# A decoder block pair on one core: first inputs issued ahead of the zero writes, and second-layer self attention without a key projection

## Chip, cores and metric

One core of a Trainium2 chip runs the whole kernel. The metric is the device time of one execution in microseconds. A change of about 1% is the least that a measurement of this kernel tells from none.

## What is computed

The input is `x`, 32 sequences of 64 tokens of width 128, and a context of the same shape. Two decoder layers follow each other, each of three sublayers, and each sublayer ends in `x = layernorm(x + f(x))`:

- Layer 0: self attention with one head (`softmax(q k^T / sqrt(128)) v`, q, k and v with a bias), cross attention to the context with 16 heads of 8, and a mixture of 64 experts with the best 6 per token and at most 64 tokens per expert, beside a shared expert.
- Layer 1: self attention with one head and without any bias, cross attention with 16 heads, and a block of attention with relative positions and a mixture of 32 experts with the best 4.

The part that the second edit touches is, in the reference:

```
q = einsum('bse,fe->bsf', x, Wq)
k = einsum('bse,fe->bsf', x, Wk)
v = einsum('bse,fe->bsf', x, Wv)
scores = einsum('bqf,bkf->bqk', q, k) / sqrt(128)
attn = softmax(scores); out = einsum('bqk,bkf->bqf', attn, v)
```

`q k^T` is `x Wq^T Wk x^T`, so with M = Wq^T Wk the scores are `(x M) x^T`.

## The kernel before, in words

The 2048 tokens are 16 tiles of 128. A group is 4 tiles (512 tokens, 8 sequences), and there are `GROUPS` = 4 groups. Within a group two streams of 2 tiles each are advanced in turn by `alternate`, on TensorE, ScalarE and VectorE alike: each engine's program is a generator per stream, and a `yield` hands over to the other stream. All matmuls of the model are in float32, which TensorE runs as two passes, so one matmul of the source is two in the trace.

**Stage A** (`pe_first`, `act_first`, `dve_first`): for each group self attention (`pe_self` with S0), cross attention (`pe_cross` with X0) and the router. It ends with VectorE filling `tab` (line 977 onward, after waiting for `tab_free`), and GpSimd scattering rows of `tab` to the HBM table `taken_rows`. That table (4096 rows of 201 floats) and `made_rows` (12288 rows of 128 floats) have to be zero before. **Stage B**: experts over 8 chunks. **Stage C** (`pe_second`, `act_second`, `dve_second`): layer 1, self attention with S1, cross attention with X1, relative attention with R1; from group 1 on it runs beside the second mixture of experts of the group before (`pe_moe`, `act_moe`, `dve_moe`; lines 540 and 546 on TensorE, 725 on ScalarE, 1060 on VectorE). In stage A and in stage C's group 0 filler matmuls (line 523) take the place of the experts.

**The order at the start.** SyncE issues ten transfers of constants (line 1143), each raising `w_in`; it waits for `zero_ready`, which VectorE raises after clearing `yrows` (line 1086); then it issues the zero writes out of `yrows`: two for the first 192 columns of `taken_rows`, four for `made_rows` (line 1152), and one for the last 9 columns of `taken_rows` (line 1154). Only then comes the loop over groups with the group's transposed inputs `xT` (line 1160), its inputs `x` (1161) and two copies of its context (1164). All of these are on SyncE's one queue. From group 1 on `xT` and `x` wait for `in_used` (raised by VectorE's residual add of self attention) and the context for `xr_done` (the end of the group before). GpSimd waits for all zero writes before it raises `tab_free` for group 0.

TensorE waits for all ten constants, multiplies `rp` (line 559), waits for ScalarE's eight copies into `pexp` (line 741) and for VectorE's `setup` (raised at line 1091 after the `bkey` products), and enters the loop of stage A.

**Self attention** (`pe_self`, `act_self`, `dve_self`): TensorE makes q (line 326), k (327) and v (329); ScalarE copies q to `qT` (627 for S0, 629 for S1), VectorE copies k to `kT` (845 for S0, 847 for S1) and v (850, 852); the scores (line 338) read `qT` and `kT`.

Of the kernel before, what the change touches and what calls it, by code (L numbers as in the profile page):

```python
# [23 lines left out]
P = 128  # L24
# [70 lines left out]
def decoder(nc, io):  # L95
    ctx = ExitStack()
    with ctx:
# [224 lines left out]
        def pe_self(pe, L, u, s, src):  # L322
            a, b, c, d = banks(s)
            tl, tk = mine(s)

            mm(bank(a)[:, 0:SW], wm[L.key + "q"], src[:, tk], start=True, stop=True).then_inc(L("q_mm"), 1)
            mm(bank(b)[:, 0:SW], wm[L.key + "k"], src[:, tk], start=True, stop=True).then_inc(L("k_mm"), 1)
            for t in range(ST):
                last = mm(tiles(c)[:, t, :], src[:, SW * s + t * P:SW * s + (t + 1) * P], wm[L.key + "v"], start=True, stop=True)
            last.then_inc(L("v_mm"), 1)  # L330
            yield

            once(pe, L("q_ready"), u, s)
            once(pe, L("k_ready"), u, s)
            for t in range(ST):
                for j in range(2):
                    cols = slice(SW * s + (2 * t + j) * SEQ, SW * s + (2 * t + j + 1) * SEQ)
                    last = mm(PS[64 * j:64 * j + 64, a, t * SEQ:(t + 1) * SEQ], qT[:, cols], kT[:, cols], start=True, stop=True)
            last.then_inc(L("s_mm"), 1)
            yield  # L340
            once(pe, L("pd_ready"), u, s, per=2)
            for t in range(ST):
                last = nc.tensor.transpose(tiles(b)[:, t, :], pd[:, ST * s + t, :], ident)
            last.then_inc(L("pT_mm"), 1)
            yield
            once(pe, L("pT_ready"), u, s)
            once(pe, L("v_ready"), u, s)
            for t in range(ST):
                last = mm(tiles(c)[:, t, :], pdT[:, ST * s + t, :], v[:, ST * s + t, :], start=True, stop=True)
            last.then_inc(L("o_mm"), 1)  # L350
            yield
# [101 lines left out]
        def pe_first(pe, g, s):  # L453
# [13 lines left out]

            once(pe, sem("xT_ready"), 2 * g + 1, s)
# [85 lines left out]
        def _(pe):  # L554
# [4 lines left out]
            mm(PS[:, 0, 0:REL], wm["rp"], co["pe"][:, 0:REL], start=True, stop=True).then_inc(sem("rp_mm"), 1)  # L559
            pe.wait_ge(sem("pexp_ready"), HH)  # L560
# [279 lines left out]
        def dve_self(d, ch, L, u, s, src):  # L840
            ba, bb, bcc, bd = banks(s)
            tl, tk = mine(s)
            once(d, L("k_mm"), u, s)
            if L.key + "k" in bc:
                V.tensor_scalar(kT[:, tk], bank(bb)[:, 0:SW], bc[L.key + "k"], None, ALU.add).then_inc(L("k_ready"), 1)
            else:
                V.tensor_copy(kT[:, tk], bank(bb)[:, 0:SW]).then_inc(L("k_ready"), 1)
# [222 lines left out]
        def _(d):  # L1070
# [18 lines left out]
            V.tensor_copy(rbase[:], co["rbase"])  # L1089
            for n in KCOLS:  # L1090
                last = V.tensor_scalar(bk[n], co["head"], bc[n + "k"], None, ALU.mult)
# [41 lines left out]
        def _(sp):  # L1133

            sp.sem_inc(sem("out_done"), 16)
            n = 0
            for dst, src in ((W[:], io["mats"]), (bcol[:], io["bcol"]), (cst[:], io["cst"]),
                             (gate_w[:], io["gate_w"]), (ws1[:], io["ws1"]), (ws3[:], io["ws3"]), (ws2[:], io["ws2"]),
                             (sel_w[:], io["sel_w"]),
                             (brow[:].rearrange("p n d -> p (n d)"),  # L1140
                              io["brow"].rearrange("n d -> (n d)").partition_broadcast(P)),
                             (gate_b[:], io["gate_b"].partition_broadcast(P))):
                sp.dma_start(dst, src).then_inc(sem("w_in"), 16)
                n += 1
            assert n == N_WLOAD

            sp.wait_ge(sem("zero_ready"), 1)
            for n, v in ((2, taken_rows[0:SLOTS, 0:3 * D // 2].rearrange("(c p n) w -> c p n w", c=2, p=P)),
                         (GROUPS, made_rows.rearrange("(c p n) w -> c p n w", c=GROUPS, p=P))):
                for c in range(n):  # L1150
                    w = v.shape[-1]
                    sp.dma_start(v[c], yrows[:].rearrange("p n d -> p (n d)")[:, 0:v.shape[2] * w].rearrange("p (n w) -> p n w", w=w))\
                      .then_inc(sem("zeroed"), 16)
            sp.dma_start(taken_rows[:, 3 * D // 2:row].rearrange("(p n) w -> p n w", p=P),
                         yrows[:].rearrange("p n d -> p (n d)")[:, 0:(SLOTS // P) * (row - 3 * D // 2)]
                         .rearrange("p (n w) -> p n w", n=SLOTS // P)).then_inc(sem("zeroed"), 16)
            with sp.Fori(0, GROUPS) as g:

                sp.wait_ge(sem("in_used"), g * 2 + 2)
                sp.dma_start(xTl, io["xT"][:, bass.ds(g * GW, GW)]).then_inc(sem("xT_in"), 16)  # L1160
                sp.dma_start(xl, x_in[:, bass.ds(g * GT, GT), :]).then_inc(sem("x_in"), 16)
                sp.wait_ge(R0("xr_done"), g * 2 + 2)
                for j in range(2):
                    sp.dma_start(ctx2[:, :, j, :], io["ctxT"][:, bass.ds(g * GW, GW)].rearrange("p (b k) -> p b k", b=GB))\
                      .then_inc(sem("ctx_in"), 16)
# [30 lines left out]
            for g in range(GROUPS):  # L1196
# [7 lines left out]
                for j in range(2):  # L1204
                    sp.dma_start(ctx2[:, :, j, :], io["ctxT"][:, g * GW:(g + 1) * GW].rearrange("p (b k) -> p b k", b=GB))\
                      .then_inc(sem("ctx_in"), 16)
# [73 lines left out]
N_WLOAD = 10  # L1280
# [62 lines left out]
```

## Time and profile before

| | us |
|---|---|
| median of the runs | 1132.3 |
| fastest and slowest run | 1126.39, 1133.49 |
| the profiled execution | 1120.44 |
| its span, first to last instruction | 1118.6 |

The profiled execution is a run of its own, beside the three. The span is what the rows of the trace lie in; its execution's time is 1.8 us longer. In the rows, times are in us from the start of the span. A mean or a tile's name in a row is over all instructions of that line.

### The profile page before, as it was taken

To read this page: it belongs to the slowest core of one execution; us is meant where nothing else is said; L and a number is where in the kernel's file an instruction comes from. 1 tells how busy PE (TensorE), PEld (TensorE's weight loads), DVE (VectorE), ACT (ScalarE), POOL (GpSimd) and SP (SyncE) were. 2 spreads that over 40 slices of the span, in tenths; PEclk is the share of its full clock that TensorE was granted. 3 is DMA by queue.
4 is the path that set the end of the run, shared out by engine and by line. 5 is a ranking of instruction groups with operands and counts; after the bars stand their busy time and mean duration, and the time that the engine had idled before them with its cause. 6 is when DMAs were issued, how large, how long until landed. Compare 5 with 4: busy or idle time off the path is not lost.

```text
span 1118.6 us, 16792 instructions
## 1 busy us (share of the span) xinstructions
PE 799.2 (71%) x5862; PEld 530.0 (47%) x5906; DVE 625.7 (56%) x1903; ACT 373.2 (33%) x722; POOL 169.1 (15%) x196
## 2 busy tenths in 40 slices
PE   0277787877747657676679687678697478697797
PEld 0145455454516524424456535455545355454575
DVE  1055645565502245455757577657568656658666
ACT  1043432425203314442235343126253125263232
POOL 0000624336173610000000000000000000000000
PEclk9999998999978979898889897689898589899699
DMA  9800101000038360071000072000054000033000
GB/s 257 211 20 1 50 1 38 1 20 1 2 102 235 102 226 1 1 259 42 0 1 2 0 229 82 2 1 1 1 184 119 9 1 1 1 112 114 10 1 10
DMA packets 50975, 68.50 MB, mean 61 GB/s; under 512 B 28444, under 2 KB 41370, under 8 KB 50011
## 3 DMA queue, kind: packets, MB, share of 16 engines
q1 hardware_dynamic: 43163, 65.79, 19.5%
q0 software_dynamic: 5632, 0.77, 0.5%
q10 hardware_dynamic: 2112, 1.05, 0.3%
q8 instruction: 41, 0.67, 0.3%
q14 instruction: 27, 0.22, 0.1%
HBM read 39.56 MB, written 39.26 MB: 70 GB/s over the span
## 4 chain that ended last, share of the span: by engine, by line
PE 51%; DVE 25%; issue 8%; ACT 5%; POOL 4%; DMA 4%; SPq 1%; DVEq 0%; POOLq 0%; ACTq 0%
PE PS L546 10%; PE PS L540 9%; PE PS L523 7%; DVE mx L927 4%; DVE work L928 4%; PE PS L422 3%; PE PS L407 3%; DVE acc L1060 3%; DVE work L925 3%; DMA land<-in_xT 3%; PE PS L387 2%; POOL rstd L1235 2%; PE PS L416 2%; PE PS L319 2%; ACT work L664 2%
## 5 line engine op out<-in xcount | busy, mean ns | idle before, releaser
L1060 DVE SCALAR_TENSOR_TENSOR acc<-PS,gate,acc 128x128 f32<-128x128 f32 x512 | 144.0, 344 | 131.8 <-PE PS L546 131.7
L546 PEld LDWEIGHTS PS<-late,land 128*128 128x128 f32 x1024 | 145.7, 209 | 106.1 <-issue 105.6
L546 PE MATMUL PS<-late,land 128*128 128x128 f32 x1024 | 149.4, 294 | 30.4 <-DVE acc L1060 30.3
L1235 POOL TENSOR_TENSOR rstd<-ve,half 128x2 f32<-128x2 f32 x64 | 43.9, 702 | 828.8 <-DVE ve L827 828.8
L523 PE MATMUL PS<-warm_b,ones_b 128*128 128x512 bf16 x476 | 148.1, 411 | 27.0 <-DMA yrows<-made_rows 17.4
L540 PE MATMUL PS<-xT,late 128*128 128x512 f32 x256 | 152.7, 683 | 18.8 <-ACT land L725 13.6
L725 ACT ACTIVATE land<-PS 128x512 f32<-128x512 f32 x128 | 77.0, 601 | 129.8 <-PE PS L540 129.4
L1242 POOL DMA_INDIRECT taken_rows<-tab,dest x96 | 93.9, 978 | 88.8 <-DVE dest L1000 61.1
L664 ACT ACTIVATE work<-work 128x1024 f32<-128x1024 f32 x48 | 51.1, 1064 | 140.6 <-DVE work L928 140.6
L416 PE MATMUL PS<-cst,work 128*128 128x128 f32 x384 | 55.4, 291 | 39.0 <-ACT work L664 39.0
L620 ACT ACTIVATE xT<-PS 128x256 f32<-128x256 f32 x48 | 18.5, 385 | 193.0 <-PE PS L319 193.0
L523 PEld LDWEIGHTS PS<-warm_b,ones_b 128*128 128x128 bf16 x520 | 50.2, 105 | 62.7 <-issue 45.2
L416 PEld LDWEIGHTS PS<-cst,work 128*128 128x128 f32 x384 | 44.7, 148 | 52.3 <-ACT work L664 51.1
L422 PEld LDWEIGHTS PS<-vexp,work 128*64 128x64 f32 x1536 | 53.0, 149 | 26.3 <-issue 22.0
L407 PE MATMUL PS<-work,qT 64*64 64x512 f32 x384 | 53.7, 613 | 12.3 <-issue 12.3
L540 PEld LDWEIGHTS PS<-xT,late 128*128 128x128 f32 x256 | 42.6, 208 | 41.0 <-ACT land L725 26.0
L650 ACT ACTIVATE work<-PS,bkey,cst 128x256 f32<-128x256 f32 x128 | 59.6, 605 | 4.2 <-PE PS L363 4.2
L422 PE MATMUL PS<-vexp,work 128*64 128x18 f32 x1536 | 57.2, 220 | 0.0
L319 PE MATMUL PS<-cst,x 128*128 128x128 f32 x64 | 16.9, 357 | 54.9 <-DVE x L833 54.9
L927 DVE TENSOR_REDUCE mx<-PS 128x16 f32<-128x1024 f32 x32 | 39.1, 1223 | 24.3 <-PE PS L407 24.3
L671 ACT ACTIVATE work<-PS 128x512 f32<-128x512 f32 x96 | 50.1, 597 | 1.2 <-PE PS L416 1.0
L387 PE MATMUL PS<-pexp,qT 64*64 64x508 f32 x256 | 45.7, 602 | 6.4 <-ACT big L659 6.4
(174 smaller groups left out, 1084.8 us busy)
## 6 DMA issues: line engine op xcount, KB each, us to landing
relbuf<-big SPq DMA_DIRECT2D x16, 1016.0 KB, 4.6
work<-in_w SPq DMA_DIRECT2D x24, 352.0 KB, 5.1
big<-relbuf SPq DMA_DIRECT2D x32, 256.0 KB, 4.2
made_rows<-yrows SPq DMA_DIRECT2D x4, 1536.0 KB, 18.4
yrows<-made_rows SPq DMA_DIRECT2D x8, 768.0 KB, 7.4
ctx<-in_ctxT SPq DMA_DIRECT2D x16, 256.0 KB, 7.5
late<-taken_rows SPq DMA_DIRECT2D x8, 402.0 KB, 6.8
taken_rows<-yrows SPq DMA_DIRECT2D x2, 1536.0 KB, 15.1
```

The costliest lines, as they stand in the source:

```text
L387: last = mm(PS[64 * j:64 * j + 64, rel_bank(a, m), 0:4 * REL], qT[rows, seq_cols(s, t, j)], pexp[rows, 4 * (r // 2):4 * (r // 2) + 4, :], ...
L407: last = mm(PS[64 * j:64 * j + 64, a + f, :], qT[rows, seq_cols(s, t, j)], kexp[rows, s, :, 2 * t + j, :], start=True, stop=True)
L416: last = nc.tensor.transpose(bank(a + half)[:, n * P:(n + 1) * P], ss[:, ST * s + t, hp * P:(hp + 1) * P], ident)
L422: last = mm(PS[64 * j:64 * j + 64, c, hp * VW:(hp + 1) * VW], pT[:, s, hp, 64 * j:64 * j + 64], vexp[:, SB * s + 2 * t + j, hp, :], start= ...
L523: mm(bank(bk), ones_b[:], warm_b[:], start=True, stop=True)
L540: mm(bank(hidden[e % n]), keys[:, e, :], xT2[:], start=True, stop=True).then_inc(F1("he_mm"), 1)
L546: last = mm(PS[:, output[(e - 1) % n], t * D:(t + 1) * D], he[:, (e - 1) % 2, t * P:(t + 1) * P], values[:, e - 1, :], start=True, stop=True)
L664: act(ss[:, ST * s + t, :], ss[:, ST * s + t, :], ACT.Exp, scale=HEAD_SCALE).then_inc(L("p_ready"), 1)
L725: act(he[:, e % 2, :], bank(hidden[e % n]), ACT.Relu).then_inc(F1("he_ready"), 1)
L927: ch(V.tensor_reduce(m, sp, AX.X, ALU.max))
L1060: last = V.scalar_tensor_tensor(acc[:, t, :], PS[:, output[(e - 1) % n], t * D:(t + 1) * D], gate[:, t, e - 1:e], acc[:, t, :], ALU.mult, ...
L1242: G.indirect_dma_start(taken_rows, bass.IndirectOffsetOnAxis(dest[:, GT * g + t, k:k + 1], 0), tab[:, t, :], None, bounds_check=SLOTS - 1, ...
```

## The change

SyncE now issues only four transfers of constants first (`W`, `bcol`, `cst`, `brow`); then the inputs and the context of group 0; then the six other constants, which raise a semaphore of their own, `late_in`, for which TensorE waits ahead of the router. The zero writes come behind these and cover each partition's stretch of `taken_rows` and `made_rows` in pieces of up to 3072 floats: 3 and 4 writes, again seven in all. The loop over groups 1 to 3 is unrolled. In stage C's self attention the k matmul and its copy are gone. M is made once on chip: the host hands over Wq and Wk untransposed, TensorE multiplies them behind `rp`, and VectorE writes the product over `wm["s1q"]` before it raises `setup`. The scores read `xT` as keys.

```
@@ -324,18 +324,21 @@
             tl, tk = mine(s)
 
             mm(bank(a)[:, 0:SW], wm[L.key + "q"], src[:, tk], start=True, stop=True).then_inc(L("q_mm"), 1)
-            mm(bank(b)[:, 0:SW], wm[L.key + "k"], src[:, tk], start=True, stop=True).then_inc(L("k_mm"), 1)
+            if L.key == "s0":
+                mm(bank(b)[:, 0:SW], wm["s0k"], src[:, tk], start=True, stop=True).then_inc(L("k_mm"), 1)
             for t in range(ST):
                 last = mm(tiles(c)[:, t, :], src[:, SW * s + t * P:SW * s + (t + 1) * P], wm[L.key + "v"], start=True, stop=True)
             last.then_inc(L("v_mm"), 1)
             yield
 
             once(pe, L("q_ready"), u, s)
-            once(pe, L("k_ready"), u, s)
+            if L.key == "s0":
+                once(pe, L("k_ready"), u, s)
+            keys_in = kT if L.key == "s0" else src
             for t in range(ST):
                 for j in range(2):
                     cols = slice(SW * s + (2 * t + j) * SEQ, SW * s + (2 * t + j + 1) * SEQ)
-                    last = mm(PS[64 * j:64 * j + 64, a, t * SEQ:(t + 1) * SEQ], qT[:, cols], kT[:, cols], start=True, stop=True)
+                    last = mm(PS[64 * j:64 * j + 64, a, t * SEQ:(t + 1) * SEQ], qT[:, cols], keys_in[:, cols], start=True, stop=True)
             last.then_inc(L("s_mm"), 1)
             yield
             once(pe, L("pd_ready"), u, s, per=2)
@@ -465,6 +468,7 @@
             pe_xT(pe, (X0("ln_ready"), g), s, x, 2 * g + 1, c)
             yield
 
+            pe.wait_ge(sem("late_in"), 16 * N_WLATE)
             once(pe, sem("xT_ready"), 2 * g + 1, s)
             for t in range(ST):
                 last = mm(tiles(a, E0)[:, t, :], xT[:, SW * s + t * P:SW * s + (t + 1) * P], gate_w[:], start=True, stop=True)
@@ -557,6 +561,7 @@
 
             pe.wait_ge(sem("w_in"), 16 * N_WLOAD)
             mm(PS[:, 0, 0:REL], wm["rp"], co["pe"][:, 0:REL], start=True, stop=True).then_inc(sem("rp_mm"), 1)
+            mm(PS[:, 1, 0:D], wm["s1q"], wm["s1k"], start=True, stop=True).then_inc(sem("qk_mm"), 1)
             pe.wait_ge(sem("pexp_ready"), HH)
             pe.wait_ge(sem("setup"), 1)
             with pe.Fori(0, GROUPS) as g:
@@ -840,11 +845,9 @@
         def dve_self(d, ch, L, u, s, src):
             ba, bb, bcc, bd = banks(s)
             tl, tk = mine(s)
-            once(d, L("k_mm"), u, s)
-            if L.key + "k" in bc:
-                V.tensor_scalar(kT[:, tk], bank(bb)[:, 0:SW], bc[L.key + "k"], None, ALU.add).then_inc(L("k_ready"), 1)
-            else:
-                V.tensor_copy(kT[:, tk], bank(bb)[:, 0:SW]).then_inc(L("k_ready"), 1)
+            if L.key == "s0":
+                once(d, L("k_mm"), u, s)
+                V.tensor_scalar(kT[:, tk], bank(bb)[:, 0:SW], bc["s0k"], None, ALU.add).then_inc(L("k_ready"), 1)
             once(d, L("v_mm"), u, s)
             if L.key + "v" in br:
                 V.tensor_tensor(v[:, tl, :], tiles(bcc), bcast(br[L.key + "v"], 1, ST), ALU.add).then_inc(L("v_ready"), 1)
@@ -1087,6 +1090,8 @@
             d.wait_ge(sem("w_in"), 16 * N_WLOAD)
             V.tensor_copy(tri_b[:], co["tri"])
             V.tensor_copy(rbase[:], co["rbase"])
+            d.wait_ge(sem("qk_mm"), 1)
+            V.tensor_copy(wm["s1q"], PS[:, 1, 0:D])
             for n in KCOLS:
                 last = V.tensor_scalar(bk[n], co["head"], bc[n + "k"], None, ALU.mult)
             last.then_inc(sem("setup"), 1)
@@ -1133,36 +1138,39 @@
         def _(sp):
 
             sp.sem_inc(sem("out_done"), 16)
-            n = 0
             for dst, src in ((W[:], io["mats"]), (bcol[:], io["bcol"]), (cst[:], io["cst"]),
-                             (gate_w[:], io["gate_w"]), (ws1[:], io["ws1"]), (ws3[:], io["ws3"]), (ws2[:], io["ws2"]),
-                             (sel_w[:], io["sel_w"]),
                              (brow[:].rearrange("p n d -> p (n d)"),
-                              io["brow"].rearrange("n d -> (n d)").partition_broadcast(P)),
-                             (gate_b[:], io["gate_b"].partition_broadcast(P))):
+                              io["brow"].rearrange("n d -> (n d)").partition_broadcast(P))):
                 sp.dma_start(dst, src).then_inc(sem("w_in"), 16)
-                n += 1
-            assert n == N_WLOAD
+
+            def inputs(g):
+                sp.dma_start(xTl, io["xT"][:, g * GW:(g + 1) * GW]).then_inc(sem("xT_in"), 16)
+                sp.dma_start(xl, x_in[:, g * GT:(g + 1) * GT, :]).then_inc(sem("x_in"), 16)
+
+            def context(g):
+                for j in range(2):
+                    sp.dma_start(ctx2[:, :, j, :], io["ctxT"][:, g * GW:(g + 1) * GW].rearrange("p (b k) -> p b k", b=GB))\
+                      .then_inc(sem("ctx_in"), 16)
+
+            inputs(0)
+            context(0)
+            for dst, src in ((gate_w[:], io["gate_w"]), (ws1[:], io["ws1"]), (ws3[:], io["ws3"]), (ws2[:], io["ws2"]),
+                             (sel_w[:], io["sel_w"]), (gate_b[:], io["gate_b"].partition_broadcast(P))):
+                sp.dma_start(dst, src).then_inc(sem("late_in"), 16)
 
             sp.wait_ge(sem("zero_ready"), 1)
-            for n, v in ((2, taken_rows[0:SLOTS, 0:3 * D // 2].rearrange("(c p n) w -> c p n w", c=2, p=P)),
-                         (GROUPS, made_rows.rearrange("(c p n) w -> c p n w", c=GROUPS, p=P))):
-                for c in range(n):
-                    w = v.shape[-1]
-                    sp.dma_start(v[c], yrows[:].rearrange("p n d -> p (n d)")[:, 0:v.shape[2] * w].rearrange("p (n w) -> p n w", w=w))\
-                      .then_inc(sem("zeroed"), 16)
-            sp.dma_start(taken_rows[:, 3 * D // 2:row].rearrange("(p n) w -> p n w", p=P),
-                         yrows[:].rearrange("p n d -> p (n d)")[:, 0:(SLOTS // P) * (row - 3 * D // 2)]
-                         .rearrange("p (n w) -> p n w", n=SLOTS // P)).then_inc(sem("zeroed"), 16)
-            with sp.Fori(0, GROUPS) as g:
+            zeros = yrows[:].rearrange("p n d -> p (n d)")
+            for buf in (taken_rows, made_rows):
+                flat = buf.rearrange("(p n) w -> p (n w)", p=P)
+                for at in range(0, flat.shape[1], GT * TOP0 * D):
+                    n = min(GT * TOP0 * D, flat.shape[1] - at)
+                    sp.dma_start(flat[:, at:at + n], zeros[:, 0:n]).then_inc(sem("zeroed"), 16)
+            for g in range(1, GROUPS):
 
                 sp.wait_ge(sem("in_used"), g * 2 + 2)
-                sp.dma_start(xTl, io["xT"][:, bass.ds(g * GW, GW)]).then_inc(sem("xT_in"), 16)
-                sp.dma_start(xl, x_in[:, bass.ds(g * GT, GT), :]).then_inc(sem("x_in"), 16)
+                inputs(g)
                 sp.wait_ge(R0("xr_done"), g * 2 + 2)
-                for j in range(2):
-                    sp.dma_start(ctx2[:, :, j, :], io["ctxT"][:, bass.ds(g * GW, GW)].rearrange("p (b k) -> p b k", b=GB))\
-                      .then_inc(sem("ctx_in"), 16)
+                context(g)
 
             sp.wait_ge(R0("xr_done"), 2 * GROUPS + 2)
 
@@ -1201,9 +1209,7 @@
                     sp.dma_start(yrows[:, mine_k, :], made_v[:, (g * GT + ST * s) * TOP0:(g * GT + ST * (s + 1)) * TOP0, :])\
                       .then_inc(sem(f"y_in{s}"), 16)
                 sp.wait_ge(R1("v_ready"), g * 8 + 4 * GROUPS)
-                for j in range(2):
-                    sp.dma_start(ctx2[:, :, j, :], io["ctxT"][:, g * GW:(g + 1) * GW].rearrange("p (b k) -> p b k", b=GB))\
-                      .then_inc(sem("ctx_in"), 16)
+                context(g)
                 if not g:
                     sp.wait_ge(sem("y_used"), 4)
                     sp.dma_start(keys, io["keys"]).then_inc(sem("kv_in"), 16)
@@ -1277,7 +1283,8 @@
                 norm(n + i)
 
 
-N_WLOAD = 10
+N_WLOAD = 4
+N_WLATE = 6
 WARM_TURNS = 38
 LATE_WARM_TURNS = 60
 NEAR = 13, 18, 23
@@ -1314,7 +1321,7 @@
         for n in "qkvo":
             m[f"x{i}{n}"] = a[f"L{i}_xattn_W{n}"].T
     for n in "qkv":
-        m["s1" + n] = a[f"L1_attn_W{n}"].T
+        m["s1" + n] = a[f"L1_attn_W{n}"].T if n == "v" else a[f"L1_attn_W{n}"]
     for n in "qkvpo":
         m["r" + n] = a[f"L1_ffn_w{n}"]
     rows = {"s0v": bq[2], "x0v": a["L0_xattn_bv"], "x0o": a["L0_xattn_bo"], "x1v": a["L1_xattn_bv"], "x1o": a["L1_xattn_bo"],
```

## Rows read from the trace of the kernel before

**Rows 1.** The page: span, slices of TensorE and the DMA engines, the chain by engine.

```profile
span 1118.6 us, 16792 instructions
...
PE   0277787877747657676679687678697478697797
...
DMA  9800101000038360071000072000054000033000
...
PE 51%; DVE 25%; issue 8%; ACT 5%; POOL 4%; DMA 4%; SPq 1%; DVEq 0%; POOLq 0%; ACTq 0%
```

**Rows 2.** The chain of waits, first 50 us: start, us, what.

```profile
20.47 28.99 DMA land<-in_xT
```

**Rows 3.** DMA of 60 to 70 us: queues, issues with KB each and us to landing.

```profile
q8 instruction: 1, 0.02, 0.6%
...
land<-in_xT SPq DMA_DIRECT2D x1, 256.0 KB, 3.5
```

**Rows 4.** Timeline, first 50 us: start, us, engine, line, op.

```profile
10.71 0.80 PE L559 MATMUL PS<-cst,W 128*128 128x127 f32 x2 [10.71 <-DMA gate_b<-in_gate_b]
...
11.54 2.16 ACT L741 ACTIVATE pexp<-PS,cst 128x127 f32<-128x127 f32 x8 [9.45 <-PE PS L559]
13.72 1.28 ACT L627 ACT_TABLE_LOAD   x1
...
49.59 1.22 PE L326 MATMUL PS<-land,W 128*128 128x256 f32 x2 [38.09 <-DMA land<-in_xT]
```

**Rows 5.** DMA issues of the first 60 us, KB each, median us to landing.

```profile
made_rows<-yrows SPq DMA_DIRECT2D x4, 1536.0 KB, 18.4
...
W<-in_mats SPq DMA_DIRECT2D x1, 1216.0 KB
```

**Rows 6.** DMA packets and MB of 0 to 8 us, then of 0 to 9.

```profile
DMA packets 1157, 2.05 MB, mean 257 GB/s; under 512 B 507, under 2 KB 979, under 8 KB 1029
...
DMA packets 1306, 2.41 MB, mean 267 GB/s; under 512 B 569, under 2 KB 1057, under 8 KB 1178
```

**Rows 7.** Groups by line: the k matmul and its copy in stage C.

```profile
L327 PE MATMUL PS<-xT,W 128*128 128x256 f32 x16 | 4.8, 379 | 0.0
...
L847 DVE COPY kT<-PS 128x256 f32<-128x256 f32 x8 | 3.3, 418 | 4.7 <-PE PS L327 4.7
```

**Rows 8.** Timeline of group 0 and the start of group 1.

```profile
66.01 0.59 PE L363 MATMUL PS<-ctx,W 128*128 128x256 f32 x2
...
104.58 0.29 DVE L977 COPY tab<-x 128x256 f32<-128x256 f32 x1
...
113.27 0.70 PE L326 MATMUL PS<-land,W 128*128 128x256 f32 x2
```

**Rows 9.** Windows in the zero writes; columns as in rows 10, last is GB/s.

```profile
18.00:24.00 6.00, 0.00 (x0) 0.00 (x0) 0.00 (x0) 0.00 (x0) 0.00 (x0) 1.00 1.15 213
24.00:38.00 14.00, 0.00 (x0) 0.00 (x0) 0.00 (x0) 0.00 (x0) 0.00 (x0) 1.00 1.01 412
38.00:48.00 10.00, 0.00 (x0) 0.00 (x0) 0.00 (x0) 0.00 (x0) 0.00 (x0) 1.00 1.05 78
```

**Rows 10.** Windows of group 0 and of 405 to 411, with their header.

```profile
core 0: us, PE busy (x) PEld busy (x) DVE busy (x) ACT busy (x) POOL busy (x), PEclk, DMA share, GB/s
49.00:113.00 64.00, 49.31 (x404) 32.19 (x410) 35.90 (x124) 24.29 (x46) 2.73 (x4) 1.00 0.07 18
...
405.00:411.00 6.00, 6.00 (x22) 2.43 (x21) 4.05 (x17) 0.00 (x0) 1.40 (x2) 0.75 0.72 257
```

**Rows 11.** The chain in stage C, group 0: start, us, what.

```profile
412.69 0.43 PE PS L326 x2
413.12 0.43 PE PS L327 x2
```

**Rows 12.** The chain in stage C, group 1: start, us, what.

```profile
549.01 0.43 PE PS L327 x2
...
557.76 1.13 DVE acc L1060 x4
```

## The prediction

> **What bounds the kernel now.** I read the page first: a span of 1118.6 us, cut into 40 slices of 28 us, and in the first two TensorE does almost nothing (tenths 0 and 2) although the DMA engines are at 9 and 8 [rows 1]. So I read the chain of waits over the first 50 us [rows 2]. It runs through VectorE's clearing of `yrows`, then through SyncE's queue issuing the zero writes (lines 1152 and 1154), and at 20.47 it comes to one transfer, the first group's transposed inputs, which holds it for 28.99 us. For the next group the same 256 KB took 3.5 us on an empty queue [rows 3]. It takes 29 us because it is issued behind 9.6 MB of zeros on the same queue. TensorE's first matmul of group 0 starts at 49.59, and 38.09 us of idle time before it are put down to that transfer [rows 4]. Nothing else was missing: the constants had landed at 10.7, ScalarE had made `pexp` by 13.70 and had loaded its next table by 15.0 [rows 4].
>
> From there the work is a chain alternating between TensorE, VectorE and ScalarE to the end: half of the chain of the page is TensorE, a quarter VectorE [rows 1]. So a microsecond off the front moves everything behind it, unless something behind it is not ready earlier too.
>
> **Part one: inputs ahead of the zeros.** What must now be there before group 0 starts: the four constant transfers (W 1216 KB [rows 5]; by their shapes brow 576 KB, 9 rows of 128 for each partition, cst 249 and bcol 3: 2.09 MB), xT and x (256 KB, 0.26 MB each). Let T be the time at which TensorE sees the four. Before, it saw ten (2.45 MB with the six late ones' 344 KB) at 10.7 [rows 4], and the queue had moved 2.05 MB by 8 and 2.41 MB by 9 [rows 6]: the semaphore came 1.6 us after as many bytes had gone. 2.09 MB were gone at 8.1, so T is 8.1 + 1.6 = 9.7; it is not under 8.1, and not over 10.7, the value with all ten.
>
> From T the start of group 0 hangs on the same things as before: `rp` matmul and eight `pexp` copies (10.7 to 13.70, so T + 3.0) before TensorE enters the loop. The added work at this place is hidden under these copies: a second 128-column matmul, which costs at most the 0.80 of the first pair, one VectorE copy of 128x128 out of PSUM (under the 0.42 of the 128x256 one of line 847), and the two `bkey` products of 8 columns (under 0.2 each, half of that) [rows 4, 7]. `setup` is then raised at T + 0.8 + 0.8 + 0.4 + 0.4 = T + 2.4, 0.6 us before the copies end. If that cover fails (the copies faster, or the matmul slower) the cost is the difference, under 1 us. ScalarE's table load ends at T + 4.3, and group 0's first q is finished 1.22 us after its start [rows 4], so at T + 4.2: a stall of 0.1 at most.
>
> The inputs: SyncE issues the four constants in about 0.4 us each from 0.81, so xT and x are issued by about 3.3. Counted as bytes, 2.61 MB have gone at 9.6, plus the same 1.6 makes 11.2, before T + 3.0 = 12.7. The start moves from 49.59 to 12.7: **-36.9 us**. Ends: T of 8.1 gives -38.5, T of 10.7 gives -35.9.
>
> Each step that moved: the two ctx transfers now follow x; ctx is first wanted 16 us after the group starts (66.01 [rows 8]), now at 29. Six late constants follow, 0.36 MB; TensorE waits for them (`late_in`) ahead of the router, which stands shortly before line 977's copies, 55 us after the start (104.58 [rows 8]); behind this wait stand the router's matmuls and all that the stream does after, but by then these constants have long landed. Then the zeros. Ahead of them are 3.5 MB, gone by about 12.1 at 0.36 MB per us [rows 6]. The zeros are 9.58 MB. Three kinds of them show in the rates of before: pieces of 768 B at 213 GB/s, rows of 12 KB at 412, and the 36-byte tails of the table (4096 rows) at 78 GB/s [rows 9]. The new form writes each partition's stretch whole, up to 12 KB, which is the middle kind: 9.58 MB at 412 GB/s is 23 us, so the end is near 35. GpSimd waits for it before `tab_free`, VectorE waits for that at line 977's copies, behind which its whole in-order queue of group 0 stands. These copies ran at 104.58 [rows 8], now 104.6 - 36.9 = 67.7. There are 32 us to spare. Group 1's xT and x wait for `in_used` and for the queue, so they land by about 40, wanted at 113.3 - 36.9 = 76. The unrolled loop on SyncE only adds instructions there; SyncE has the time.
>
> What is new is that 9.6 MB of writes run beside group 0's first 24 us, where before the queues were nearly empty (18 GB/s from 49 to 113 [rows 10]). In the run of before an engine computed beside a full queue at 405 to 411: TensorE's matmuls filled 6.00 of 6 us at 257 GB/s [rows 10]. So I take 0 for data. For code, two instruction blocks, one on each of two queues, were fetched in 60 to 70 [rows 3], which falls at 23 to 33 now, among the zeros. Cost between 0 (fetched ahead) and one full backlog, the 18.4 us from issue to landing of a zero write [rows 5]; I take 0, nearest to the 405 to 411 row, where nothing stalled. The Trainium skill, DMA: Bandwidth & Descriptors, section Queues, rings and completion order, says that a DMA engine goes round robin between queues packet by packet, so that a fetch on its own queue passes the backlog; by that the cost is that of a few packets, about my 0. By Runtime: NRT & Kernel Launch, section Instruction fetch mechanics, a taken branch out of the pages held forces a fetch before anything goes on; that would be where a price appears. No row of before shows either.
>
> TensorE's granted clock was 1.00 over group 0, in which it was busy for 49.3 of 64 us [rows 10]. A tenth less clock there would cost at most 4.9 us; I take nothing, since the rows show nothing lower in this stage. The 37 us of waiting that go held no computing, so I move all of the rest by a constant.
>
> **Part two: no key projection in stage C.** Gone per stream and group: the two passes of the k matmul and a VectorE copy `kT`, 0.42 [rows 7]. In group 0 of stage C the chain is TensorE alone through this place: q 0.43, k 0.43, then v, for each of two streams, and the scores' matmuls start behind them [rows 11]. In the groups beside the mixture of experts it is the same, with expert matmuls between [rows 12]. VectorE's copy is not on the chain: TensorE, still at the v matmuls, comes to the scores later than it ends. So 0.43 for each of 2 streams in 4 groups: 8 x 0.43 = **-3.4 us**. Ends: 0, if what follows (VectorE's accumulation, line 1060, next on the chain at 557.76) sets the pace anyway, and 8 x (0.43 + 0.42) = -6.8 if VectorE's copy counts too. The scores now read `xT` in place of `kT`, same shape, same cost; `xT` is rewritten only behind the scores.
>
> **Sum.** The profiled execution took 1120.44 us, 1.8 over its span. 1120.4 - 36.9 - 3.4 = 1080.1. The runs shown have a median of 1132.3, 11.9 above the profiled one; a constant shift carries over: 1132.3 - 40.3 = **1092.0 us**. Terms alone give 1132.3 - 45.3 = 1087 to 1132.3 - 35.9 = 1096.4. The runs of before scatter by -5.9 and +1.2 about their median.
>
> **The rivals.**
> (a) Group 0 slowed by the zeros, through code fetches or the memory ports. For it: the overlap is new. Against: the 405 to 411 row. Price up to 18.4: 1092 + 3 to 18, so 1095 to 1110; middle 1103.
> (b) The start is gained less, since the first inputs arrive late: with small packets (x 512 B, ctx 256 B) among them the queue slows to 213 GB/s [rows 9]. Then xT, x and ctx (1.05 MB) take 4.9 us behind T of 10.7, start at 15.6: 2.9 more, 1095. It stays within the range.
> (c) Slower than before: the new zero writes are cut into small packets. If all 9.58 MB went at the tails' 78 GB/s they would take 123 us from 12, to 135; `tab_free`, and VectorE with it, would wait from 67.7 to 135, +67: 1092 + 67 = 1159. It decides against the change once the zeros end over 40 us behind 67.7, at 108, a rate under 100 GB/s. Against: these stretches are as long as those that went at 412.
> (d) The change doesn't do what it says in part two: nothing gained in stage C because VectorE sets the pace: 1095.4.
> (e) Same as before within 1%: (a) at its worst, twice over: 1121 or more.
>
> **How the numbers follow.** The forecast as it stands, with (b) and (d) that differ from it by 3: 0.83. (a) 0.13. (c) 0.02. (e) 0.02. A measurement tells about 1% of this kernel, 11 us, from no change. Faster by over 1% is the forecast and (a), 0.96; within 1% 0.02; slower by over 1% 0.02. The range: 1087 to 1096 of the terms, widened below by 5 for the scatter of the runs and above to (a)'s first part: 1082 to 1101.
>
> **What would show it.** Right: first matmul of group 0 at 11.2 to 13.7 and its idle time ended by ScalarE's `pexp`, not by a DMA; `rp`'s pair at 8.1 to 10.7; zero writes that end near 35 and no wait on `tab_free`, the first line 977 near 67.7; group 0's stretch 63 to 65 long; 16 k matmuls at line 327's successor in place of 32 and no `kT` copy in stage C; a stage C shorter by 3 to 4 us. Wrong: a start after 16, idle time ended by DMA; gaps put down to "issue" in the first 24 us of group 0; line 977 behind a wait; stage C of unchanged length, or longer through a lower granted clock.

## The result, and the profile after

| | before | after |
|---|---|---|
| median of the runs, us | 1130.24 (4 runs) | 1089.92 (4 runs) |
| fastest and slowest | 1126.39, 1133.49 | 1086.61, 1091.29 |
| the profiled execution | 1120.44 | 1089.28 |
| its span | 1118.6 | 1087.5 |

The ratio is 0.964, with a 95% interval of 0.9599 to 0.9682: 40.3 us between the medians. The forecast was 1092.0 us, a gain of 40.3 on the median known then. That the two gains agree to a tenth is luck: the median of before had moved by 2.1 us with its fourth run, and the interval alone is 9 us wide.

The page of the changed kernel, its span and the slices of TensorE and of the DMA engines (the counterpart of [rows 1]):

```profile
span 1087.5 us, 16710 instructions
...
PE   4877787877477476785786985679687678697897
...
DMA  9401010000374500530000260000081000032000
```

TensorE is now at 4 and 8 tenths in the first two slices, where it was at 0 and 2, and the DMA engines are at 9 and 4 (9 and 8 before): the zeros now lie beside group 0 and are over sooner.

The timeline of the start (counterpart of [rows 4]):

```profile
8.62 0.79 PE L563 MATMUL PS<-cst,W 128*128 128x127 f32 x2 [8.62 <-DMA brow<-in_brow]
...
9.21 0.64 PE L564 MATMUL PS<-W 128*128 128x128 f32 x2
9.45 2.16 ACT L746 ACTIVATE pexp<-PS,cst 128x127 f32<-128x127 f32 x8 [7.38 <-PE PS L563]
9.88 0.29 DVE L1094 COPY W<-PS 128x128 f32<-128x128 f32 x1 [0.98 <-PE PS L564]
10.09 0.35 DVE L1096 TENSOR_SCALAR bkey<-cst,bcol 128x8 f32<-128x8 f32 x2
...
11.95 1.22 PE L326 MATMUL PS<-land,W 128*128 128x256 f32 x2 [2.11 <-ACT pexp L746]
```

The reader is to see three things. TensorE sees its four constant transfers at 8.62, not at 10.7. The added product (line 564) is done and copied at 10.17, and `bkey` at 10.44, over a microsecond before `pexp` ends at 11.61. And the idle time ahead of group 0's first matmul at 11.95 is put down to ScalarE's `pexp`, no longer to a DMA. The start moved by 37.6 us, against the 36.9 forecast.

The windows of the zero writes, on whose last column, GB/s, the argument rests (counterpart of [rows 9]), and the first copy into `tab`:

```profile
core 0: us, PE busy (x) PEld busy (x) DVE busy (x) ACT busy (x) POOL busy (x), PEclk, DMA share, GB/s
...
20.00:30.00 10.00, 6.74 (x40) 4.83 (x42) 5.02 (x22) 2.82 (x7) 1.36 (x2) 1.00 1.01 422
...
34.00:36.00 2.00, 1.04 (x10) 0.11 (x2) 1.40 (x2) 2.00 (x5) 0.00 (x0) 1.00 1.05 412
36.00:38.00 2.00, 1.63 (x10) 0.35 (x10) 1.69 (x2) 1.03 (x2) 0.00 (x0) 1.00 0.81 241
```

```profile
66.64 0.30 DVE L980 COPY tab<-x 128x256 f32<-128x256 f32 x1
```

The writes run at 412 to 422 GB/s and thin out before 38 (35 was forecast); VectorE comes to `tab` at 66.64 without idle time before it (67.7 was forecast). The chain of waits in group 0 of stage C (counterpart of [rows 11]) has lost both of its k pieces:

```profile
377.97 0.43 PE PS L326 x2
378.40 0.45 PE PS L330 x4
378.85 0.43 PE PS L527 x2
379.28 0.43 PE PS L326 x2
379.71 0.44 PE PS L330 x4
380.20 0.38 PE PS L527
380.58 0.38 PE PS L341 x8
```

So each place looks as forecast. But the two profiled executions lie 31.2 us apart, not 40.3. The marks of the two traces show where this went: the start of group 0 is 37.6 us earlier, stage B's first work (339.98 before, 305.30 after) 34.7, and group 1's first reduction in stage C (535.48 and 506.72) 28.8; after that the distance grows to 31.2. Of the 8.9 us lost, 5.9 go in group 0 of stage C. From its first reduction to the next group's it takes 135.1 us before (400.37 to 535.48) and 141.0 after (365.68 to 506.72). Whether the change did that was the question of some of the runs.

### The profile page after: what moved, and what is told of

It reads as the page before. It is cut to its first block, busy times and chain, and to the rows that moved or that the text cites. A ratio compares the mean times of both kernels' runs of the same rounds, so it can differ in the third digit from the quotient of the medians.

```text
span 1087.5 us, 16710 instructions
## 1 busy us (share of the span) xinstructions
PE 809.4 (74%) x5848; PEld 535.5 (49%) x5892; DVE 622.6 (57%) x1896; ACT 373.3 (34%) x722; POOL 169.0 (16%) x196
## 4 chain that ended last, share of the span: by engine, by line
PE 53%; DVE 26%; issue 8%; ACT 5%; POOL 4%; DMA 3%; DVEq 0%; SPq 0%; POOLq 0%; ACTq 0%
PE PS L550 10%; PE PS L544 9%; PE PS L527 7%; DVE mx L930 4%; DVE work L931 4%; PE PS L425 3%; DVE acc L1063 3%; PE PS L410 3%; DVE work L928 3%; PE PS L419 2%; PE PS L390 2%; POOL rstd L1241 2%; PE PS L319 2%; PE PS L370 2%; ACT work L669 2%
## 5 line engine op out<-in xcount | busy, mean ns | idle before, releaser
L527 PE MATMUL PS<-warm_b,ones_b 128*128 128x512 bf16 x476 | 152.0, 419 | 27.7 <-DMA yrows<-made_rows 17.5
L425 PEld LDWEIGHTS PS<-vexp,work 128*64 128x64 f32 x1536 | 55.2, 154 | 28.1 <-issue 24.0
L425 PE MATMUL PS<-vexp,work 128*64 128x18 f32 x1536 | 59.5, 224 | 0.0
```

The lines of the kernel that those rows point to most:

```text
L425: last = mm(PS[64 * j:64 * j + 64, c, hp * VW:(hp + 1) * VW], pT[:, s, hp, 64 * j:64 * j + 64], vexp[:, SB * s + 2 * t + j, hp, :], start= ...
L527: mm(bank(bk), ones_b[:], warm_b[:], start=True, stop=True)
```

## The experiments

Ratios are to the kernel before, in the same rounds on the same chip; 0.001 is 1.1 us.

| kernel | ratio | 95% interval | median, us |
|---|---|---|---|
| changed kernel again | 0.9634 | 0.9596 to 0.9671 | 1091.0 |
| part one alone | 0.9655 | 0.9623 to 0.9687 | 1094.7 |
| part two alone | 0.9989 | 0.9969 to 1.0008 | 1132.1 |
| zeros cut as before | 0.9613 | 0.9581 to 0.9644 | 1091.9 |
| k matmul back, unread | 0.9682 | 0.9659 to 0.9704 | 1094.4 |
| part one, k matmul three times | 0.9773 | 0.9746 to 0.9801 | 1105.4 |
| zeros doubled | 0.9589 | 0.9550 to 0.9628 | 1084.8 |
| zeros tripled | 0.9795 | 0.9762 to 0.9828 | 1106.8 |
| earlier start | 0.9622 | 0.9593 to 0.9650 | 1087.6 |
| kernel before again | 0.9995 | 0.9972 to 1.0019 | 1131.8 |

**Do the parts add?** Part one alone restores the k matmul and its copy in stage C:

```
-            if L.key == "s0":
-                mm(bank(b)[:, 0:SW], wm["s0k"], src[:, tk], ...)
+            mm(bank(b)[:, 0:SW], wm[L.key + "k"], src[:, tk], ...)
...
-            mm(PS[:, 1, 0:D], wm["s1q"], wm["s1k"], ...)
```

> Part one alone: the new order of SyncE's transfers and the whole-row zero writes; stage C's self attention keeps its k matmul and copy. Theory (the two parts add, 37 and 3.4 us): group 0 starts near 12, the median is 37 us under the kernel before and 3.4 over the changed kernel in the same rounds (ratio to before near 0.967). Rival P (the key projection was worth nothing, its gain is lost to a lower granted clock): equal to the changed kernel within 1 us. Rival Q (part two is worth more than its matmuls, up to 6.8 us): 7 us over the changed kernel.

Part two alone puts the opposite edit on the kernel before.

> Part two alone on the kernel before: product of the query and key matrices made once, no k matmul and no copy in stage C; the inputs still come behind the zeros. Theory: 3.4 us under the kernel before (ratio 0.997). Rival P: equal to it (1.000), or over it if the added product and wait delay the start, which would show as a later first matmul than 49.6. Rival Q: 7 us under (0.994).

> The changed kernel as it is, for the comparison in the same rounds and for a second trace. Theory (the trace of before fell on a favourable granted clock, 0.894, and that of after on a usual one): ratio near 0.964 again, start of group 0 at 12, and the span lies where its clock puts it: each 0.01 of granted clock is some 3 to 5 us. Rival R (the change itself lowers the granted clock in stage C, which costs the 9 us by which the two traces differ less than the medians): the clock of this trace is at or under 0.875 while traces of the kernels with the inputs behind the zeros stay near 0.894.

Part one gives nearly everything, 0.9655. What part two adds is 2.4 us by one pair (0.9655 and 0.9634) and 1.2 by the other (1.0000 and 0.9989); both fit 3.4, and neither interval excludes 0. So whole runs do not tell rival P (part two worth nothing) from 3.4. In these traces the start of group 0 was 11.7 for part one alone and 53.0 for part two alone. The latter is later than the 49.6 of the first trace of before, but the added product is not seen in it: its 41.34 us of idle time are ended by the landing of xT, and the unchanged kernel's second trace, below, starts at 52.64.

**The k matmul by dose.** Times of whole runs are too coarse for 3.4 us, so I also read the place itself: the time from a group's first q matmul (line 326) to the transposes of its probabilities, which wait for the scores (line 343 in the kernel before).

> The changed kernel with a matmul of the k matmul's size put back (times the value matrix), whose result nothing reads; no copy on VectorE and no wait. Theory (the gain of part two is TensorE's 0.43 us per stream and nothing of VectorE's 0.42): equal to part one alone, 3.4 us over the changed kernel. Rival Q (VectorE's copy counts): between the two or equal to the changed kernel.

```
             if L.key == "s0":
                 mm(bank(b)[:, 0:SW], wm["s0k"], ...).then_inc(L("k_mm"), 1)
+            else:
+                mm(bank(b)[:, 0:SW], wm["s1v"], src[:, tk], start=True, stop=True)
```

> Part one alone with stage C's k matmul done three times in place of once: a dose of the suspected cost upwards. Theory (each k matmul of 0.43 us lies on the chain, 8 of them per dose): 2 doses give 6.9 us over part one alone, 10 over the changed kernel. Rival P (the matmul lies beside VectorE's work and costs nothing): equal to part one alone within 2 us.

```
+            if L.key == "s1":
+                for again in range(2):
+                    mm(bank(b)[:, 0:SW], wm["s1k"], src[:, tk], start=True, stop=True)
             mm(bank(b)[:, 0:SW], wm[L.key + "k"], ...).then_inc(L("k_mm"), 1)
```

| kernel | stage C, group 0, us | group 1, us |
|---|---|---|
| before | 6.69 | 11.55 |
| part one alone | 6.69 | 11.56 |
| k matmul back, unread | 6.69 | 11.55 |
| changed kernel | 5.83 | 10.69 |
| part two alone | 5.83 | 10.69 |
| k matmul three times | 8.42 | 13.28 |

Without the matmul it is 0.86 us less, twice 0.43; with two doses more it is 1.73 more. VectorE's copy is worth nothing: the unread matmul alone brings the whole 0.86 back. The chain in group 1 of part one alone, of the changed kernel, and of the threefold kernel (start, us, what) shows it piece by piece:

```profile
521.57 0.43 PE PS L326 x2
522.01 0.43 PE PS L327 x2
522.44 0.44 PE PS L329 x4
522.88 0.86 PE PS L541 x2
```

```profile
520.21 0.43 PE PS L326 x2
520.64 0.45 PE PS L330 x4
521.08 0.86 PE PS L544 x2
```

```profile
528.66 0.43 PE PS L326 x2
529.09 0.86 PE PS L329 x4
529.96 0.43 PE PS L330 x2
530.39 0.44 PE PS L332 x4
```

Line 327 of the first is missing in the second, and stands in the third as 329 and 330 with three times its length. So the step of the mechanism is shown: the matmul lies on the chain, VectorE's copy does not, and rival Q falls. From stage C's first reduction to the end, the traces with one k matmul took 724.6 (before again), 724.8 (part one alone) and 724.4 us (unread), and six without it 718.1 to 721.8, in the middle 721.6: 3.0 less. The two traces with a favourable group 0, told of below, differ by 3.6: 718.3 with it (before) and 714.6 without (zeros doubled).

But these 3.0 us are not 4 times 0.86. Behind group 0 the gain at the place is whole in some traces only: in six of the seven without the matmul the granted clock fell to its lower level at the place in one or two groups, and the stretch took 10.79 to 11.57 there; in the four with one k matmul it never did (after the change, groups 2 and 3 took 11.57 and 11.31 in the first trace, 10.68 and 10.69 in the second). And what is gained at a place is not kept as it is. The times from one group's first reduction to the next one's (the last: to the end):

| us | group 0 | group 1 | group 2 | group 3 |
|---|---|---|---|---|
| before again | 140.8 | 174.7 | 174.4 | 234.7 |
| part one alone | 140.9 | 174.9 | 174.6 | 234.5 |
| k matmul back, unread | 140.7 | 174.7 | 174.3 | 234.7 |
| changed kernel, first trace | 141.0 | 172.2 | 174.6 | 233.9 |
| changed kernel again | 140.8 | 172.2 | 173.1 | 232.0 |
| part two alone | 140.8 | 172.3 | 176.1 | 232.3 |
| zeros cut as before | 140.7 | 172.2 | 174.7 | 233.9 |

In group 0 nothing of the 0.86 is left, in group 1 the gain is 2.5, and behind it the traces without the matmul scatter. Group 0 shows where it goes, in the stretch that begins 24.4 us behind the first reduction, in the second trace of before and in that of the changed kernel (columns as above):

```profile
428.70:432.10 3.40, 2.55 (x15) 1.98 (x16) 1.31 (x5) 1.30 (x4) 0.83 (x2) 1.00 0.01 2
```

```profile
392.20:395.60 3.40, 3.35 (x10) 2.31 (x11) 0.60 (x2) 0.77 (x2) 0.03 (x1) 0.51 0.00 0
```

The granted clock is 1.00 in the one and 0.51 in the other. Behind it ScalarE's first activation of cross attention (`work<-PS,bkey,cst`) starts 27.2 us after the first reduction with the k matmul and 28.0 without it: ahead by 0.9, then behind by 0.75. All seven traces without the matmul have this stretch at the lower clock. Of the four with it, the first trace of before has it too and the other three do not (the threefold kernel has one 3 us later), so the matmul's absence alone does not decide it; what does stays open. This is the loss that rival P named. In group 0 it takes all of the gain; over stage C 3.0 us remain.

The whole runs of the threefold kernel overshoot: 0.0118 over part one alone is 13 us where 6.9 were expected. The spans are 14.2 apart. 2.9 of that is stage A's group 0 (59.71 us from its start to `tab`, against 56.83), where the two programs are the same; the mean granted clock was 0.91 over it, against 0.97. In stage C it is 10.4 us from the first reduction to the end in place of 6.9, 3.5 too many, and it is not shown whether the dose or the clock makes them.

**Does the form of the zero writes matter, or their place?** The old code of the writes, put behind the first inputs:

> The changed kernel with the zero writes cut as before (768-byte pieces, 12 KB rows, 36-byte tails), but still behind the first inputs. Theory (only the order matters, the form of the writes is hidden): the zeros take about 38 us from 12 to 50, line 977's counterpart still runs at 67 without a wait, and the time equals the changed kernel's within 1 us. Rival S (small packets beside group 0 slow its work or the landing of its context): 2 us or more over the changed kernel, seen in group 0's length over 63.7 us.

```profile
core 0: us, PE busy (x) PEld busy (x) DVE busy (x) ACT busy (x) POOL busy (x), PEclk, DMA share, GB/s
30.00:40.00 10.00, 8.77 (x52) 5.34 (x51) 4.90 (x8) 7.78 (x17) 0.00 (x0) 0.93 1.01 341
40.00:50.00 10.00, 8.22 (x105) 4.57 (x103) 6.59 (x10) 4.88 (x7) 0.00 (x0) 1.00 1.21 304
50.00:54.00 4.00, 2.86 (x29) 2.19 (x27) 2.45 (x4) 2.18 (x5) 0.00 (x0) 1.00 0.77 20
```

Windows of that kernel, last column GB/s: the small tails are done after 50, where the whole rows were done before 38. The copies into `tab` still ran without a wait, at 69.71, and the ratio, 0.9613, is the changed kernel's within the intervals. Only the order counts; the new form is worth nothing at this length. Group 0 was longer, 57.7 us to `tab` in place of 54.7, which is rival S's sign, though the whole time shows nothing of its price. The packets need not be the reason: part two alone, with a nearly empty queue beside most of group 0, took 58.0. Both traces have a stretch of group 0 at the lower granted clock (0.51 from 28.0 to 31.4, and 0.50 from 69.4 to 72.8), and the changed kernel's second trace, with whole rows, has one too and took 56.9.

**How much cover do the zeros have, and what do they cost beside group 0?** Spare tables are zeroed ahead of the real ones:

```
-            for buf in (taken_rows, made_rows):
+            for buf in (*spare, taken_rows, made_rows):
```

> The changed kernel with 19.2 MB more of zero writes, to two spare copies of the tables, ahead of the real ones, and GpSimd waits for all. Theory (the zeros are hidden until they pass the first copies into tab, at 66.6): 28.7 MB at 412 GB/s from 12 end at 82, VectorE waits for tab_free from 66.6 to 82, and the time is 15 to 17 us over the changed kernel's, with group 0 up to that wait as long as before. Rival V (writes beside group 0 slow its engines or its code fetches): more than 17 us, part of it as a longer stretch from 12 to the wait.

> The changed kernel with 9.6 MB more of zero writes to spare copies ahead of the real ones. Theory (hidden until they pass 66.6): 19.2 MB at the rate of zeros_x3, which ended 28.7 MB at 85, end near 61, so there is no wait for tab_free and the time equals the changed kernel's within 1.5 us. Rival V (writes beside group 0 cost by themselves): half of the 15 us of zeros_x3, 7 us over the changed kernel.

The tripled kernel, first copy into `tab`, and windows of its group 0 and of the wait:

```profile
85.09 0.30 DVE L982 COPY tab<-x 128x256 f32<-128x256 f32 x1 [18.15 <-POOLq L1267]
```

```profile
core 0: us, PE busy (x) PEld busy (x) DVE busy (x) ACT busy (x) POOL busy (x), PEclk, DMA share, GB/s
12.20:68.00 55.80, 44.38 (x365) 28.90 (x372) 28.46 (x80) 23.16 (x45) 2.73 (x4) 1.00 1.00 413
...
76.00:84.00 8.00, 0.00 (x0) 0.00 (x0) 0.00 (x0) 0.00 (x0) 0.00 (x0) 0.50 0.98 376
84.00:88.00 4.00, 0.00 (x0) 0.00 (x0) 2.75 (x20) 0.00 (x0) 0.00 (x0) 0.50 0.15 46
```

Idle time of 18.15 us, ended by GpSimd's `tab_free`, at the copies where rival (c) of the prediction put its wait. The ratio is 0.0161 over the changed kernel in its own rounds: 18 us, against 15 to 17 expected. The doubled kernel, windows at the end of its zeros, and its first copy into `tab`:

```profile
56.00:60.00 4.00, 2.52 (x17) 1.70 (x15) 2.22 (x12) 0.49 (x2) 0.15 (x1) 1.00 0.94 361
60.00:64.00 4.00, 2.77 (x10) 1.82 (x10) 1.20 (x4) 0.77 (x2) 1.21 (x2) 0.58 0.49 152
```

```profile
68.67 0.30 DVE L982 COPY tab<-x 128x256 f32<-128x256 f32 x1
```

Its writes are over before 64, nothing waits, and it is not slower than the changed kernel (0.9589; rival V wanted 7 us more; its trace had a favourable clock in stage C, of which below). The tripled kernel's first window is the cleanest reading: 413 GB/s and a DMA share of 1.00 beside all of group 0. From its start at 12.16 to the beginning of the wait (85.09 less 18.15) group 0 took 54.8 us. The traces of group 0 have to be compared by their clock. Without a stretch at the lower clock (behind the first microseconds, in which a matmul pass of 128x256 took 0.63 us in place of 0.38 in all of them) it took 54.7, 54.8 and 54.8 us with the zeros beside it (changed kernel, unread, tripled), and 55.0 and 55.3 with a nearly empty queue (both traces of before). With one such stretch it took 56.8 to 57.7 with the zeros, and 58.0 with the queue as before (part two alone); with three times as much of it 59.7 (the threefold kernel). So zeros beside compute cost nothing here at an equal clock until somebody waits for them. Whether they make such a stretch likelier (six of nine traces with them, one of three without) is not shown; in two of the six it came at 60.6, when the zeros of part one alone were long over.

**Was the trace of before a usual one?**

> The kernel before, unchanged, for a second trace. Theory (the first trace of before was a favourable one: 1120.4 us where every timed run took 1126 or more, with a granted clock of 0.92 in group 0 of stage C, where all traces since have 0.82 to 0.87): the ratio is 1.00 and this trace gives 1126 to 1136 us, with 128 to 130 us from group 0's self attention in stage C to the next group's first reduction, not 123. Rival R (the change lowers the clock there): it repeats 123 us and 0.92.

Its first matmul of group 0, and its stage C from the first reduction on (columns in the header row):

```profile
52.64 0.79 PE L326 MATMUL PS<-land,W 128*128 128x256 f32 x1 [40.90 <-DMA land<-in_xT]
```

```profile
core 0: us, PE busy (x) PEld busy (x) DVE busy (x) ACT busy (x) POOL busy (x), PEclk, DMA share, GB/s
404.00:545.00 141.00, 106.43 (x735) 59.07 (x736) 77.61 (x186) 47.71 (x90) 6.85 (x10) 0.82 0.29 98
```

The same stretch of the first trace of before, then of the changed kernel's:

```profile
400.00:535.00 135.00, 98.27 (x724) 55.09 (x737) 77.33 (x185) 47.38 (x90) 6.86 (x10) 0.89 0.30 103
```

```profile
366.00:507.00 141.00, 106.42 (x720) 59.15 (x733) 76.71 (x185) 47.48 (x90) 6.85 (x10) 0.82 0.29 96
```

The second trace of the unchanged kernel starts 3.05 us later, because the transfer of xT landed later, and takes 140.8 us (404.34 to 545.17) where the first took 135.1; TensorE's granted clock is 0.82 there, as in the changed kernel, and 0.89 in the first trace. TensorE's instructions are the same, and it is busy for 106.4 us in place of 98.3. Of the twelve traces taken, ten take 140.6 to 144.2 us from reduction to reduction, with the zeros before or beside group 0 and with or without the k projection. The two others are the first trace of before (135.1) and the doubled zeros (134.5, which explains that kernel's low time). So both outcomes occur with either order: rival R falls as the reason of the 5.7 us, and the first trace of before was a favourable one. The runs themselves say the same: within one kernel the time tends to follow the clock. Of 17 runs of before in the first rounds, the fastest (1129.1) had 0.888 and the slowest (1139.7) 0.881; the changed kernel had 0.885 at 1087.8 and 0.869 at 1097.5.

**A version with less in front of group 0.** Only what self attention needs is loaded ahead of the inputs; the preparation for stage C moves into TensorE's wait behind stage A; GpSimd clears `yrows`:

```
-            for dst, src in ((W[:], io["mats"]), (bcol[:], ...), (cst[:], ...), (brow[:], ...)):
+            for dst, src in ((W[:, 0:3, :], io["mats"][:, 0:3, :]), (bcol[:], ...), (cst[:], ...), (brow[:, 0, :], ...)):
...
             inputs(0)
+            for dst, src in ((W[:, 3:, :], ...), (brow[:, 1:, :], ...)):
+                sp.dma_start(dst, src).then_inc(sem("w_in"), 16)
```

> The changed kernel with less in front of group 0: only stage A's self attention matrices, the biases, the constants and one row vector (0.5 MB) are loaded ahead of xT and x; the rest of W and of the row vectors comes behind them; the rp and query-key products and the eight pexp copies move behind stage A, where TensorE waits for the scatter; yrows is cleared by GpSimd. Theory (the start is bound by T, the landing of 2.09 MB, plus 3.0 us of pexp copies): group 0 starts near 7 instead of 12 and the median is 4 to 6 us under the changed kernel's. Rival U (what is gained at the start is given back, as a wait for the rest of W ahead of cross attention or for the zeros, now written later since GpSimd clears slowly): start near 7 but a gap at cross attention or at the copies into tab, and less than 2 us gained.

```profile
9.33 1.22 PE L326 MATMUL PS<-land,W 128*128 128x256 f32 x2 [9.33 <-DMA land<-in_xT]
```

```profile
DMA packets 1006, 0.99 MB, mean 124 GB/s; under 512 B 211, under 2 KB 871, under 8 KB 997
...
land<-in_xT SPq DMA_DIRECT2D x1, 256.0 KB, 6.6
...
cst<-in_cst SPq DMA_DIRECT2D x1, 249.0 KB, 2.9
```

Group 0 starts at 9.33, not near 7, and its idle time is again ended by the landing of xT. So its expectation of 7 failed. The DMA rows point to the reason: by 8 us this kernel had moved 0.99 MB in 1006 packets, 9 of them of 8 KB or more, where the kernel before had moved 2.05 MB in 1157, 128 of them of 8 KB or more [rows 6]. Against the changed kernel's second trace 2.7 us were gained at the start and 2.2 of them were still there at group 3 of stage A. The ratio, 0.9622, cannot be told from the changed kernel's 0.9634 and 0.964. It may be the better kernel by 2 us; these runs do not show it. Rival U's gap is not there either: group 0 took 57.3 us to `tab`, against 56.9.

## Why the prediction was right, and where a step of it was not

- **Inputs ahead of the zeros, -36.9.** Mechanism and size held: -37.6 against the same trace. T came at 8.6, not at 9.7: the lag of 1.6 us behind the bytes was too long (when TensorE saw the four, the queue had moved 2.24 MB in all, hardly more than their 2.09); the stretch from T to the start was 3.3, not 3.0. Against the second trace of before (52.64) the same start is 40.7 earlier: the length of the zero writes varies by 3 us from run to run, and my term was read from a short one.
- **Cover for the added product.** It held, with 1.2 us to spare (10.44 to 11.61).
- **Zeros over by 35, `tab` at 67.7, no wait.** 38, 66.64, none. The wait of rival (c), for `tab_free`, exists as a mechanism: it appeared once the writes were tripled.
- **No cost of zeros beside group 0, nor of code fetches.** Shown by the doubled and tripled kernels; rival (a), which I gave 0.13, falls. The row that I took the 0 from was weak ground: at 405 to 411 the DMA share was 0.72 and the granted clock 0.75. In the changed kernel one instruction block on each of two queues was fetched between 23 and 33, beside 428 GB/s, and nothing stalled. The Trainium skill, DMA: Bandwidth & Descriptors, section Queues, rings and completion order, has a DMA engine take turns between queues at each packet, so such a fetch need not wait for the whole backlog. The trace agrees as far as it goes: group 0 took 54.7 us, not longer than before.
- **Part two, -3.4, on TensorE alone.** The mechanism held at its place: 0.86 us where the clock was full, restored by the matmul alone. Rival (d) falls in the traces; whole runs only bracket it (1.2 to 5 us, from three pairs of kernels). Multiplying it to 8 x 0.43 did not hold group by group: nothing was left of it in group 0, 2.5 us were gained in group 1, and the rest scatters with the clock. That the middle of stage C came out 3.0 shorter, near 3.4, is in part luck. The prediction named a lower granted clock among the signs of being wrong, but put no price on it.
- **"I move all of the rest by a constant": this step failed for the profiled execution.** The sum against its own time was 1080.1 and the changed kernel's was 1089.3. What lies behind the start is not the same from one execution to the next: the first trace of before held a 5.7 us shorter group 0 in stage C and a 3.0 us shorter wait at the start than its second. The forecast of the median came out because the terms were subtracted from the median, not because the rest stood still, and with luck: the start is worth 37.6 us against one trace of before and 40.7 against the other. That 1120.4 lay 6 us under the fastest of three timed runs should have told me so beforehand.

## What to carry to other kernels

On one queue, put what the first matmul waits for ahead of writes that nobody needs for 50 us, and find out by a dose (twice, three times the bytes) how much cover these writes have, not by making them faster. What a removed operation takes off the chain can be read from a few rows at its place to 0.01 us when whole runs scatter by 10; but follow it to the next marks before multiplying it, since here 0.86 us of it was gone some 10 us later in one group and had become 2.5 us in another. And when a trace is faster than every timed run, take a second one before a term or a constant is read from it.

## What the runs showed of the hardware

- Writes at 413 GB/s beside all compute engines slowed none of them: group 0 of stage A took 54.8 us beside them, and 55.0 and 55.3 with a nearly empty queue.
- The same program got a granted clock of 0.89 in one execution and 0.82 in the other over one stretch of stage C, and took 5.7 us more with the lower one.
- In one stretch of stage C's group 0 the granted clock was at 0.50 to 0.51 in all seven traces without the k matmul, and at 1.00 in three of the four with it; the 0.86 us gained just before were lost there.
- In the first 8 us, 1006 packets with 9 of 8 KB or more moved 0.99 MB, and 1157 packets with 128 of 8 KB or more 2.05 MB.
